# Dense part of the first top layer ahead, the last or-transpose behind the first top piece, and the last two layers held in rows

## What was changed

- T1's dense part and bias (`aux_x`) are multiplied when O2 begins, in place of when T1 begins. Its load is issued as two DMAs, the bias row apart.
- The turn of O2's second half comes behind piece 64 (T1's first), in place of ahead of it.
- The 512 -> 256 layer has its operands exchanged: the hidden `h1` is stationary (64 columns), the weights move (128 columns), and the two halves of the 256 outputs go to partitions 0 to 63 and 64 to 127 of one bank. Its bias is in that bank beforehand: VectorE spreads bias and `W_top3` over columns, and two transposes, behind piece 51, put them in rows; VectorE copies the rows of `W_top3` to SBUF.
- The last two layers end in one VectorE instruction, ReLU times `W_top3` with a sum along the row, and one product with `fold` that adds the two halves and turns the result. ScalarE's share of the second ReLU goes.

```diff
+TOP_TURN_AT, TOP_KEEP_AT = START[A2] + 3, START[O2] - 1
 TURN = {..., (O2, 0): 1,
-        (T1, 0): 1}
+        (O2, 1): 1, (T1, 0): 1}
...
 # ScalarE
                 if n == AUX_AT:
-                    act.dma_start(aux_x[:, 0:D1 + B], aux[:, 0:D1 + B]).then_inc(aux_in, 16)
+                    act.dma_start(aux_x[0:DENSE, 0:D1 + B], aux[0:DENSE, 0:D1 + B]).then_inc(aux_in, 16)
+                    act.dma_start(aux_x[DENSE:, 0:D1 + B], aux[DENSE:, 0:D1 + B]).then_inc(aux_in, 16)
                     act.dma_start(w2[:, :, :], w_top2).then_inc(w2_in, 16)
...
-            act.wait_ge(top2_done, 1)
-            nc.scalar.activation(h2[:, 0, :], PS[:, TOP2_BANK, 0:B], ACT.Relu, bias=cst[:, C_COL:C_COL + 1])\
-                .then_inc(h2_ready_act, 1)
 # VectorE
                 if n == REST_AT:
                     add_rest()
+                    V.tensor_copy(top_columns[:, :, :], along(cst[:, C_COL:C_COL + 4], 4, B)).then_inc(top_spread, 1)
+                if n == TOP_KEEP_AT:
+                    dve.wait_ge(top_turned, 1)
+                    V.tensor_copy(w3_rows[:, :], PS[:, TOP2_BANK + 1, 0:P]).then_inc(w3_kept, 1)
...
-            dve.wait_ge(top2_done, 2)
-            V.tensor_scalar(h2[:, 1, :], PS[:, TOP2_BANK + 1, 0:B], cst[:, C_COL + 1:C_COL + 2], 0.0, ALU.add, ALU.max)\
-                .then_inc(h2_ready_dve, 1)
+            dve.wait_ge(top2_done, 1)
+            dve.wait_ge(w3_kept, 1)
+            V.scalar_tensor_tensor(out=h2_w3[:, :], in0=PS[:, TOP2_BANK, 0:P], scalar=0.0, in1=w3_rows[:, :],
+                                   op0=ALU.max, op1=ALU.mult, accum_out=y_part[:, :]).then_inc(y_summed, 1)
 # TensorE
-                if n == START[T1]:
+                if n == TOP_TURN_AT:
+
+                    pe.wait_ge(pair_kept, 6)
+                    pe.wait_ge(top_spread, 1)
+                    for i in range(2):
+                        ins = nc.tensor.matmul(PS[:, TOP2_BANK + i, 0:P],
+                                               top_columns[:, 2 * i:2 * i + 2, :].rearrange("p m b -> p (m b)"), eye,
+                                               start=True, stop=False, skip_group_check=True)
+                    ins.then_inc(top_turned, 1)
+                if n == START[O2]:
 
                     pe.wait_ge(evacuated, 8)
                     pe.wait_ge(aux_zeroed, 1)
-                    pe.wait_ge(aux_in, 16)
+                    pe.wait_ge(aux_in, 32)
                     for half in range(2):
                         nc.tensor.matmul(accumulator(T1, half), aux_x[:, D1:],
                                          aux_x[:, D1 // 2 * half:D1 // 2 * (half + 1)],
                                          start=True, stop=False, skip_group_check=True)
-                    turn_half(O2, 1)
...
             for half in range(2):
                 pe.wait_ge(h1_ready, half + 1)
-                for m in range(D2 // P):
-                    for k in range(2 * half, 2 * half + 2):
-                        ins = nc.tensor.matmul(PS[:, TOP2_BANK + m, 0:B], w2[:, k, P * m:P * (m + 1)], h1[:, k, :],
-                                               start=k == 0, stop=k == D1 // P - 1, skip_group_check=True)
-                    if half:
-                        ins.then_inc(top2_done, 1)
-            for m in range(D2 // P):
-                if m == 0:
-                    pe.wait_ge(h2_ready_act, 1)
-                else:
-                    pe.wait_ge(h2_ready_dve, 1)
-                ins = nc.tensor.matmul(PS[0:1, 0, 0:B], cst[:, C_COL + 2 + m:C_COL + 3 + m], h2[:, m, :],
-                                       start=m == 0, stop=m == D2 // P - 1)
+                for k in range(2 * half, 2 * half + 2):
+                    for m in range(D2 // P):
+                        ins = nc.tensor.matmul(PS[B * m:B * (m + 1), TOP2_BANK, 0:P], h1[:, k, :], w2[:, k, P * m:P * (m + 1)],
+                                               start=False, stop=False, skip_group_check=True)
+            ins.then_inc(top2_done, 1)
+            pe.wait_ge(y_summed, 1)
+            ins = nc.tensor.matmul(PS[0:1, 0, 0:B], y_part[:, :], fold, start=True, stop=True)
             ins.then_inc(y_done, 1)
```

More of the change, by code:

```diff
@@ L126, in tower @@
         h1 = sb("h1", [P, D1 // P, B])
-        h2 = sb("h2", [P, D2 // P, B])
+        top_columns = sb("top_columns", [P, 4, B])
+        w3_rows = sb("w3_rows", [P, P])
+        h2_w3 = sb("h2_w3", [P, P])
+        y_part = sb("y_part", [P, 1])
         y = sb("y", [1, B])
@@ L173, in tower @@
         or_h_ready, z_ready = sem("or_h_ready"), sem("z_ready")
-        h1_ready, top2_done, h2_ready_act, h2_ready_dve, y_done, y_ready = (
-            sem("h1_ready"), sem("top2_done"), sem("h2_ready_act"), sem("h2_ready_dve"), sem("y_done"), sem("y_ready"))
+        top_spread, top_turned, w3_kept = sem("top_spread"), sem("top_turned"), sem("w3_kept")
+        h1_ready, top2_done, y_summed, y_done, y_ready = (
+            sem("h1_ready"), sem("top2_done"), sem("y_summed"), sem("y_done"), sem("y_ready"))
         def bank(b, n=4):
@@ L678, in _ @@
             pe.wait_ge(w2_in, 16)
-            pe.wait_ge(pair_kept, 6)
             for half in range(2):
                 pe.wait_ge(h1_ready, half + 1)
-                for m in range(D2 // P):
-                    for k in range(2 * half, 2 * half + 2):
-                        ins = nc.tensor.matmul(PS[:, TOP2_BANK + m, 0:B], w2[:, k, P * m:P * (m + 1)], h1[:, k, :],
-                                               start=k == 0, stop=k == D1 // P - 1, skip_group_check=True)
-                    if half:
-                        ins.then_inc(top2_done, 1)
-            for m in range(D2 // P):
-                if m == 0:
-                    pe.wait_ge(h2_ready_act, 1)
-                else:
-                    pe.wait_ge(h2_ready_dve, 1)
-                ins = nc.tensor.matmul(PS[0:1, 0, 0:B], cst[:, C_COL + 2 + m:C_COL + 3 + m], h2[:, m, :],
-                                       start=m == 0, stop=m == D2 // P - 1)
+                for k in range(2 * half, 2 * half + 2):
[5 more added lines that the diff above has]
+            ins = nc.tensor.matmul(PS[0:1, 0, 0:B], y_part[:, :], fold, start=True, stop=True)
             ins.then_inc(y_done, 1)
```

## The computation

```python
# e: 512 x 8 fields x 1024, gathered from eight tables
t  = tanh(relu(x_not @ Wn1 + bn1) @ Wn2 + bn2)            # N1, N2; replaces the fields of not_idx
and_out = relu(concat(pair) @ Wa1 + ba1) @ Wa2 + ba2      # A1, A2; two pairs
or_out  = relu(concat(pair) @ Wo1 + bo1) @ Wo2 + bo2      # O1, O2; one pair
z = (and_out.sum(1) + or_out.sum(1) + fields_that_are_left) / count
h = concatenate([z, dense_ctx], axis=1)                   # 512 x (1024 + 16)
h = maximum(h @ W_top1 + b_top1, 0.0)                     # T1: 1040 -> 512
h = maximum(h @ W_top2 + b_top2, 0.0)                     # 512 -> 256
y = h @ W_top3                                            # 256 -> 1
```

## The kernel as it stood

| | us |
|---|---|
| time before, median of 3 runs (lowest, highest) | 132.75 (131.21, 135.33) |
| the profiled execution's own time | 131.0 |
| span of its slowest core, core 2 (the eight: 127.6 to 129.2) | 129.2 |
| TensorE busy in it | 107.5 (83%) |
| VectorE, ScalarE busy | 59.1 (46%), 52.7 (41%) |
| DMA, share of the chain that ended last | 52% |
| data read by a core | 38.58 MB, mean 299 GB/s |

### Its profile

How to read it: one execution, slowest core, us unless ns; L and a number is a source line. 1 busy time by engine, 2 the same in 40 slices (tenths; PEclk the granted TensorE clock), 3 DMA queues, 4 the chain that set the end, 5 groups by cost and what they waited for, 6 DMA issues and landing times.

```text
span 129.2 us, 1466 instructions; the slowest of 8 cores (127.6 to 129.2 us)
## 1 busy us (share of the span) xinstructions
PE 107.5 (83%) x537; PEld 69.9 (54%) x537; DVE 59.1 (46%) x102; ACT 52.7 (41%) x77; POOL 6.2 (5%) x11
## 2 busy tenths in 40 slices
PE   6997799681959899999899999875896555599994
PEld 6996556570748688888688542411241111144782
DVE  2849397335379999999999920000000000010101
ACT  1245654608998997999940110200110000101040
POOL 3365000000000000000000000000000000000000
PEclk9999999999999999999999999999999999999999
DMA  3999999999999999999999999999999999995000
GB/s 68 276 283 294 312 335 353 316 339 335 335 355 347 340 342 358 342 340 353 345 332 345 326 362 327 351 327 340 309 315 330 358 312 299 342 384 195 22 0 0
DMA packets 6390, 38.58 MB, mean 299 GB/s; under 512 B 849, under 2 KB 977, under 8 KB 2416
## 3 DMA queue, kind: packets, MB, share of 16 engines
q1 hardware_dynamic: 5474, 35.67, 81.6%
q0 software_dynamic: 576, 2.10, 5.8%
q10 hardware_dynamic: 334, 0.73, 2.1%
HBM read 38.49 MB, written 0.00 MB: 298 GB/s over the span
## 4 chain that ended last, share of the span: by engine, by line
DMA 52%; PE 26%; DVE 10%; issue 5%; DVEq 2%; SPq 2%; ACT 1%; ACTq 0%
DMA w_raw<-weights 52%; PE PS L624 12%; DVE w_part L427 8%; PE PS L607 7%; PE PS L558 3%; DVEq L495 2%; PE PS L685 1%; SPq L221 1%; PE PS L526 1%; DVE not_h L500 1%; ACT w_part L258 1%; PE PS L664 1%; ACT out_rows L266 0%; PE PS L542 0%; SPq L208 0%
## 5 line engine op out<-in xcount | busy, mean ns | idle before, releaser
L427 DVE TENSOR_TENSOR w_part<-w_raw,w_part 128x1024 fp32r<-128x1024 f32 x32 | 37.7, 1220 | 13.8 <-ACT w_part L258 12.0
L258 ACT ACTIVATE w_part<-w_raw 128x1024 fp32r<-128x1024 f32 x32 | 32.7, 1051 | 14.7 <-DMA w_raw<-weights 14.6
L266 ACT ACTIVATE out_rows<-PS 128x512 f32<-128x512 f32 (+1 forms) x12 | 6.7, 559 | 47.2 <-PE PS L624 40.2
L607 PE MATMUL PS<-w_part,and_x 128*128 128x512 f32 x96 | 22.5, 392 | 0.0
L473 DVE SCALAR_TENSOR_TENSOR z<-PS,small,not_rest 128x256 f32<-128x256 f32 x2 | 1.0, 484 | 44.0 <-PE PS L558 44.0
L607 PEld LDWEIGHTS PS<-w_part,and_x 128*128 128x128 f32 x96 | 17.9, 188 | 3.7
L624 PE MATMUL PS<-w_raw,or_x 128*64 128x512 f32 x64 | 15.1, 602 | 2.9 <-DMA w_raw<-weights 2.9
L607 PE MATMUL PS<-w_part,not_h 128*128 128x512 f32 x48 | 12.3, 402 | 4.3 <-DVE not_h L500 4.3
L607 PE MATMUL PS<-w_part,not_x 128*128 128x512 f32 x48 | 12.4, 404 | 1.7 <-DVE w_part L427 1.1
L607 PEld LDWEIGHTS PS<-w_part,not_h 128*128 128x128 f32 x48 | 8.6, 188 | 6.6 <-DVE not_h L500 5.0
L607 PEld LDWEIGHTS PS<-w_part,not_x 128*128 128x128 f32 x48 | 8.5, 188 | 4.9 <-issue 1.4
(11 more groups left out here) (87 smaller groups left out, 66.7 us busy)
## 6 DMA issues: line engine op xcount, KB each, us to landing
w_raw<-weights SPq DMA_DIRECT2D x31, 1024.0 KB, 15.8
w_raw<-weights SPq DMA_DIRECT2D x6, 512.0 KB, 15.1
w<-w_top ACTq DMA_DIRECT2D x1, 512.0 KB, 17.3
cst<-consts ACTq DMA_DIRECT2D x1, 103.0 KB
xt<-biases ACTq DMA_DIRECT2D x2, 28.0 KB
pair_rows<-table,row_at POOLq DMA_INDIRECT x3, 15.0
aux_x<-aux ACTq DMA_DIRECT2D x1, 38.2 KB
int_in<-ints SPq DMA_DIRECT2D x1, 18.0 KB, 2.0
```

The costliest lines, as they stand in the source:

```text
L258: nc.scalar.activation(w_part[:, n % W_SLOTS, 0], raw_piece(n), ACT.Copy).then_inc(w_hi, 1)
L266: nc.scalar.activation(out_rows[:, NTH[s, half] % 2, 0:n], accumulator(s, half), ACT.Copy)\
L427: V.tensor_tensor(w_part[:, n % W_SLOTS, 1], raw_piece(n), w_part[:, n % W_SLOTS, 0].bitcast(FP32), ALU.subtract).then_inc(w_lo, 1)
L607: ins = nc.tensor.matmul(accumulator(s, half), x_part, w_part[:, n % W_SLOTS, part, kk, :], start=(n, kk, i) == (0, 0, 0), stop=False, ski ...
```

## Timing with the edit

Faster: a run takes 1.2% less time than it did.

| | before | after |
|---|---|---|
| time, median of 22 runs each, us | 131.94 (131.11 to 135.33) | 130.54 (129.22 to 133.35) |
| ratio, 95% interval | | 0.988 (0.9848 to 0.9911) |
| profiled execution, us | 131.0 | 129.59 |
| spans of the eight cores in it, us | 127.6 to 129.2 | 126.7 to 127.8 |

What follows compares the result with a forecast made beforehand. The prediction took the end as a single TensorE chain without gaps over 0.4 us; 0.9 - 0.1 + 0.7 gave about 1.5 us, from 132.75 to 131.2. With the profiled 131.0, likeliest 130.9 us, range 129.2 to 132.4.

Steps and rivals of the forecast that it cites:

- the new order: Between O2 and T1: piece 64 fills ScalarE's evacuation, three pieces instead of four follow the turn; saves 0.9 us.
- the rows: Last two layers, 64 stationary columns: matmuls 0.8 us less, VectorE's last step longer; net 0.7 us.
- the two parts: First, dense part and turn at O2's end, 0.9 us less 0.1; second, last two layers in rows, 0.7 us.
- about 1.1 us: Sixteen instructions of the 512 -> 256 layer: 1.97 us becomes about 1.1 us, so 0.8 us less.
- VectorE's last step: End of the last layers: grows from 0.28 us to an estimated 0.4, one final product following as before.
- waits of 0 to 0.3 us: TensorE in T1: pieces 64, 66 and 67 wanted as the weight stream fades; waits 0 to 0.3 us, entered as 0.1.
- The added transposes and copies, the split load and the spread: Two added transposes and the spread, in stretches that wait for weights: under 1 us, nothing at the end.
- `z`'s second half: In T1: piece 66 comes a piece after the turn, so this half is in time.

Runs made afterwards that it cites:

- the order alone: Kernel before with only the dense part moved to O2's start and the turn of O2's second half put behind piece 64: ratio 0.9977 (0.9942 to 1.0012).

## Looking back

### Why the prediction was right on the sum, and wrong on one of its terms

The forecast was 130.9 us (129.2 to 132.4) and a gain of 1.5 us or 1.1%, made of 0.9 us for the new order, less 0.1 us of waits, and 0.7 us for the rows. Measured were 130.54 us and a ratio of 0.988 (0.9848 to 0.9911), about 1.6 us; in a repeat, on a chip where the kernel before took 133.64 us, the ratio was 0.9945 (0.9905 to 0.9986), 0.7 us. The two intervals just overlap near 0.991, and the two parts, timed alone, multiply to 0.992 (0.9977 x 0.9941). That the sum met the first measurement so closely is in part luck. It counted 0.8 us for the order, waits included, and with the order alone the mean span of the cores fell by 0.29 us.

**The main cause: the rows.** With the last two layers in rows and nothing else of note changed at the end, the ratio was 0.9941 (0.9912 to 0.997) and the mean span of the cores 0.86 us less, against 0.29 us for the order alone. From T1's last evacuation to the issue of the output every core went from 3.90 to 3.07 us. The forecast had 0.7 us.

- The 512 -> 256 layer: sixteen instructions took 1.97 us and now take 1.09 us (forecast "about 1.1 us"). The forecast's own working, half of T1's 0.115 us for each of sixteen, gives 0.92 us; measured were 0.068 us each. With 128 stationary columns the weight loads took 1.86 us of the 1.97, 0.116 us each, nearly the whole stretch; with 64 they take 0.85 us of the 1.09, 0.053 each (granted clock 1.00 in both). The Trainium skill, "TensorE: Matmul & The Clock Gate", section "LDWEIGHTS (loading the stationary operand)", gives columns / 1.2 in ns, which makes an estimate of 107 and 53 ns: the trace agrees with the second and lies 9 ns above the first. The same swap is named in "TensorEngine Tiling (Array Packing)" of the Trainium skill, section "Performance Considerations", for a moving side of at most 64, as swapping the two operands and taking two column tiles; here it took the stretch from 1.97 to 1.09 us. The loads of before, on core 2:

```profile
124.78 1.86 PEld L685 LDWEIGHTS PS<-h,w 128*128 128x128 f32 x16
```

- VectorE's last step was 0.28 us and became 0.29 us, with 0.08 us for reading the accumulator that overlap its end (from 0.22 to 0.30 us). The forecast of 0.4 us was too high: the final product came 0.36 us after the step began instead of 0.34. ScalarE's share had run ahead of VectorE's, under the last products (126.37 to 126.68 us, VectorE's from 126.81), so leaving it out saved nothing. Before, on core 2:

```profile
126.37 0.31 ACT L360 ACTIVATE h<-PS,cst 128x64 f32<-128x64 f32 x1 [1.15 <-PE PS L685]
```

**The order was worth more on its own chain, and less in the kernel.** The forecast counted one T1 piece, 0.9 us. With T1's weight loads left out of both kernels, so that nothing can wait for them, the stretch from O2's last evacuation to T1's goes from 5.70 to 4.64 us on every core, 1.06 us. The dense part (L664) had not only covered the evacuation but also ended 0.3 us behind it: with the dense part moved ahead and the turn left in its old place the stretch was 5.40 us where nothing was waited for.

**The step that failed: "waits of 0 to 0.3 us", entered as 0.1.** In the changed kernel's profile TensorE waited for T1's weights on seven of eight cores, 0.53 us on the mean and up to 1.08; with the order alone 0.63 us, in the repeat of the whole change 0.74 us. The cost is larger than the listed waits: the stretch was 5.47 us on the mean and 4.64 us with the loads left out, 0.83 us where the forecast had 0.1. With the order alone the mean span fell by 0.29 us and the ratio was 0.9977 (0.9942 to 1.0012), not distinguishable from no change. The forecast read the fading of the DMA view on one core and took its weights as being there just in time. It did not ask how that margin spreads over eight cores, and core 2 was the one with the most of it. These are the DMA views of the kernel before from 110 us on, half a microsecond per column, of core 2 and then of core 5:

```profile
GB/s 197 320 295 418 410 434 426 401 410 369 352 369 320 279 320 205 164 98 74 74 49 16 0 0 0 0 0 0 0 0 0 0 0 0 0 0 1 0 0 0
...
GB/s 336 377 336 279 270 229 205 197 213 295 369 336 320 328 377 393 369 205 148 74 74 33 0 0 0 0 0 0 0 0 0 0 0 0 1 0 0 0 0 0
```

Summed from the right, 0.5 MB were left to come at 117.0 us on core 2, 1.1 us before ScalarE began to evacuate O2's second half (118.11). On core 5 it was at 117.9 us, 1.6 us after that start (116.27), and on the mean of the eight cores 0.4 us after. Core 5 also had the longest stretch of the kernel before, 6.44 us.

Nor did it see that piece 64, put ahead of the turn, makes the turn wait for a load that it does not need: with the order alone core 0's piece came 1.95 us late and the turn with it. In the old order the dense part and the turn were 2.1 us of work that needed none of the streamed weights, and hid most of this; there, taking T1's loads out changed the time by nothing that can be measured (ratio 1.0007, 0.9967 to 1.0046), and the stretch from 5.83 to 5.70 us on the mean.

**What was right besides.** The added transposes and copies, the split load and the spread cost nothing that can be seen: with them in and the order as before, the kernel showed all of the rows' gain, and the stream faded no later on the mean of the cores (0.5 MB left to come at 117.67 us, against 117.66). `z`'s second half was in time on every core (VectorE's 0.48 us ran under the first of the three pieces).

**What stays open.** The two parts alone give 0.29 + 0.86 = 1.15 us of mean span and, in the first measurement, the whole gave about 1.6 us by the ratio. The mean span there was 127.30 ± 0.06 us, against 128.54 in the one profiled execution of the kernel before, 1.24 us less and close to the 1.15. A repeat of the whole gave 0.96 us of mean span and 0.7 us by the ratio. So an extra gain of the two together is not shown; what made the first ratio the better of the two is not settled. In the repeat, moving the turn brought nothing to be measured: with the turn in its old place the mean span was the same 129.01 us. What the order would bring to the time with weights in hand was seen core by core (1.06 us), not cleanly in the time of the slowest core (ratio 0.9876, 0.9789 to 0.9963, for both parts together without T1's loads).

### What to carry to other kernels

Work that needs no load, standing between the last long transfer and its consumer, is a cushion: before moving it away, look on every core at how late the consumer's weights come, and count only the part of the gain that lies above that lateness. Behind the last transfer the chain was safe ground: here the 0.83 us taken there came off on every core, and the mean span fell by 0.86 us. For small fp32 layers with few examples, hold the examples stationary (64 columns) and move the weights, in two column halves, if the weight loads take most of the matmul stretch, as they did here (1.86 us of 1.97).

### What the runs showed of the hardware

- VectorE's instruction with a sum along the row is followed by a separate read of the accumulator, 0.08 us, starting 0.22 us after the 0.29 us instruction began. The Trainium skill says so of such operations ("VectorE: DVE Perf Modes", section "Two Vector instructions with no wait between them": two instructions, the main one and an accumulator read), and the trace agrees.
- TensorE's turn began 0.05 us after ScalarE's evacuation ended (120.94 against 120.89).
- The last weights' lateness differs by more than 1 us between cores of one chip in one run (0.00 to 1.08 us in the changed kernel, 0.00 to 1.95 us with the order alone), although every core loads the same bytes. In the changed kernel the cores also reach the end of O2 up to 2.6 us apart (115.94 to 118.53 us).
